# Spectral mixing kernel: another interleaving of the forward jobs, and half of the row differences moved to GpSimd

### What is the reference?

```python
# x: (4, 512, 128, 128), all float32
Z = jnp.fft.rfft2(x, axes=(-2, -1), norm='ortho')        # (4, 512, 128, 65), complex
# 8 groups of 64 channels; w1, w2: complex (8, 64, 64), b1, b2: complex (8, 64)
hr, hi = _complex_linear(Zr, Zi, w1_real, w1_imag, b1_real, b1_imag)
hr = gelu(hr); hi = gelu(hi)                              # exact gelu
yr, yi = _complex_linear(hr, hi, w2_real, w2_imag, b2_real, b2_imag)
yr = _softshrink(yr, 0.01); yi = _softshrink(yi, 0.01)
mask = first 64 rows and first 33 columns of the spectrum
Z_out = jnp.where(mask, y, Z)
y = jnp.fft.irfft2(Z_out, s=(h, w), axes=(-2, -1), norm='ortho')
y = jnp.einsum('oc,bchw->bohw', fuse_w, y)                # (512, 512) over channels
return x + y
```

### Which lines change?

In blocks 1 to 3 (`if cb`), the difference of every even s1 job is made by GpSimd right after its sum; VectorE makes those of the odd jobs. In block 0 VectorE still makes all. A new semaphore counts GpSimd's differences, and the readers wait through `folded`. The order of jobs of blocks 0, 1 and 2 is written anew: the s1 pairs of the next block are spread up to the end of the block, four of the eight pairs from the one before i1 0 on; i1 3 and i0 of a block move behind the next block's first s2 job. The order of the last block is as before.

```diff
-S1_PAIR_BEFORE = (("s2", 0), ("l1", 1), ("l1", 2), ("l1", 3), ("l1", 4), ("l1", 5))
-FIRST_ORDER = (("s1", 2), ("row", 0), ("s1", 6), ("s2", 0), ("s1", 2), ("s2", 1), ("s1", 2), ("l1", 0), ("s2", 2), ("l1", 1), ("l2", 0), ("s1", 2),
-               ("l1", 2), ("l2", 1), ("l2", 2), ("s1", 2), ("t", 0), ("row", 1), ("next", 2), ("s2", 3), ("s2", 4), ("next", 2), ("l1", 3), ("s2", 5),
-               ("next", 2), ("l1", 4), ("l2", 3), ("next", 2), ("l1", 5), ("l2", 4), ("next", 2), ("l2", 5), ("t", 1), ("next", 2))
+FIRST_ORDER = (("s1", 2), ("row", 0), ("s1", 6), ("s2", 0), ("s1", 2), ("l1", 0), ("s2", 1), ("l2", 0), ("s1", 2), ("l1", 1), ("s2", 2),
+               ("l2", 1), ("s1", 2), ("l1", 2), ("s1", 2), ("l2", 2), ("row", 1), ("s2", 3), ("t", 0), ("next", 2), ("l1", 3), ("s2", 4),
+               ("l2", 3), ("next", 2), ("s2", 5), ("l1", 4), ("next", 2), ("l1", 5), ("l2", 4), ("next", 2), ("l2", 5), ("t", 1), ("next", 2),
+               ("i1", 0), ("next", 2), ("t", 2), ("t", 3), ("next", 2), ("i1", 1), ("t", 4), ("next", 2), ("i1", 2))
+LATER_ORDER = (("s2", 0), ("back", 0), ("s2", 1), ("l1", 0), ("next", 2), ("l1", 1), ("l2", 0), ("s2", 2), ("l1", 2), ("l2", 1),
+               ("next", 2), ("l1", 3), ("l2", 2), ("s2", 3), ("s2", 4), ("l1", 4), ("l2", 3), ("next", 2), ("l1", 5), ("l2", 4),
+               ("next", 2), ("t", 0), ("t", 1), ("l2", 5), ("next", 2), ("i1", 0), ("next", 2), ("t", 2), ("t", 3), ("next", 2),
+               ("i1", 1), ("t", 4), ("next", 2), ("i1", 2))
...
-        for stage, j in FIRST_ORDER if cb == 0 else MLP_ORDER:
-            if cb == 0:
+        for stage, j in (FIRST_ORDER, LATER_ORDER, LATER_ORDER, MLP_ORDER)[cb]:
+            if cb < last:
...
+                elif stage == "back":
+                    jobs += last_rows_back(cb - 1)
...
-            if (stage, j) in S1_PAIR_BEFORE:
-                jobs += some_s1(2)
...
-        if cb < last:
-            jobs += some_s1(2)
-            jobs += [("i1", 0, cb), ("i1", 1, cb), ("t", 2, cb), ("t", 3, cb), ("t", 4, cb)]
-            jobs += some_s1(S1_JOBS) + [("i1", 2, cb)] + (last_rows_back(cb) if cb < last - 1 else [])
...
+        def folded(eng, n):
+
+            eng.wait_ge(fold_even, n + 1)
+            if n < S1_JOBS:
+                eng.wait_ge(fold_odd, n + 1)
+            elif n % 2:
+                eng.wait_ge(fold_odd, S1_JOBS + (n + 1 - S1_JOBS) // 2)
+            else:
+                eng.wait_ge(fold_odd_pool, (n - S1_JOBS) // 2 + 1)
...
                     if step % 2 and step + 1 < CB * S1_JOBS:
-                        fold_back(step + 1)
+                        if step + 1 < S1_JOBS:
+                            fold_back(step + 1)
                         fold_back(step + 2)
...
                     nc.gpsimd.tensor_tensor(fold[:, n % FOLDS, 0, :, :], there, back, ALU.add).then_inc(fold_even, 1)
+                    if cb and n % 2 == 0:
+                        nc.gpsimd.tensor_tensor(fold[:, n % FOLDS, 1, :, :], there, back, ALU.subtract).then_inc(fold_odd_pool, 1)
```

More of the change, by code:

```diff
@@ L120, in forward_jobs @@
                 continue
-            if cb == last and (stage, j) in I2_BEFORE:
+            if (stage, j) in I2_BEFORE:
                 jobs.append(("i2", I2_BEFORE.index((stage, j)), cb))
-            if (stage, j) in S1_PAIR_BEFORE:
-                jobs += some_s1(2)
             jobs.append((stage, j, cb))
-            if cb == last and (stage, j) == ("s2", 0):
+            if (stage, j) == ("s2", 0):
                 jobs += last_rows_back(cb - 1)
-        if cb < last:
-            jobs += some_s1(2)
-            jobs += [("i1", 0, cb), ("i1", 1, cb), ("t", 2, cb), ("t", 3, cb), ("t", 4, cb)]
-            jobs += some_s1(S1_JOBS) + [("i1", 2, cb)] + (last_rows_back(cb) if cb < last - 1 else [])
-        else:
+        if cb == last:
             jobs += [("i1", 0, cb), ("i1", 1, cb), ("t", 2, cb), ("t", 3, cb), ("mix", 0, cb), ("t", 4, cb), ("i1", 2, cb), ("i1", 3, cb)]
@@ L272, in spectral_mix @@
         row_x_in, row_out, row_in = sem("row_x_in"), sem("row_out"), [sem(f"row_in{n}") for n in range(2)]
-        fold_even, fold_odd = sem("fold_even"), sem("fold_odd")
+        fold_even, fold_odd, fold_odd_pool = sem("fold_even"), sem("fold_odd"), sem("fold_odd_pool")
         f_w_in, const_in, g_hi_ready, g_ready = sem("f_w_in"), sem("const_in"), sem("g_hi_ready"), sem("g_ready")
@@ L368, in _ @@
                     q = cb * X_CHUNKS + (j + 1) * S1_C // XC - 1 + XB
-                    sp.wait_ge(fold_even, cb * S1_JOBS + j + 1)
-                    sp.wait_ge(fold_odd, cb * S1_JOBS + j + 1)
+                    folded(sp, cb * S1_JOBS + j - 1)
+                    folded(sp, cb * S1_JOBS + j)
                     if q < CB * X_CHUNKS:
@@ L500, in forward_job @@
                     step = cb * S1_JOBS + j
-                    pe.wait_ge(fold_even, step + 1)
-                    pe.wait_ge(fold_odd, step + 1)
+                    folded(pe, step)
                     for i in range(S1_C):
@@ L846, in ask_weights, with negate_weights @@
                 pool.dma_start(mlp_w[:, cb % 2, :, :], mlp[cb, :, :, :]).then_inc(w_in, 16)
-            def negate_weights(cb, folded):
+            def negate_weights(cb, n):
                 w = mlp_w[:, cb % 2, :, :]
                 pool.wait_ge(w_in, cb * 16 + 16)
-                pool.wait_ge(fold_even, folded)
+                pool.wait_ge(fold_even, n)
+                if cb:
+                    pool.wait_ge(fold_odd_pool, (n - S1_JOBS) // 2)
                 if cb:
```

### Where does the old version spend its time?

One profiled execution on the slowest core, in us unless ns is written; L12 is line 12 of the kernel. 1 busy time (PEld: TensorE's weight loads), 2 busy tenths in 40 slices (PEclk: granted clock), 3 DMA queues, 4 the chain that ended last, 5 costly groups with the idle time before them and its releaser, 6 DMA issues.

```text
span 507.4 us, 11192 instructions; the slowest of 8 cores (495.8 to 507.4 us)
## 1 busy us (share of the span) xinstructions
PE 449.5 (89%) x4532; PEld 357.1 (70%) x4532; DVE 362.4 (71%) x658; ACT 192.7 (38%) x370; POOL 187.0 (37%) x157
## 2 busy tenths in 40 slices
PE   3638979679898998988887889999999999999997
PEld 3536777557776667766674557888888888888885
DVE  1618687958668975679877868777777777777762
ACT  1204735524465654657667832111111111111110
POOL 4535436524235243452012014444433333444440
PEclk9957878868888888989999999999999999999999
DMA  8945465549834389383842156999888888876114
GB/s 251 330 157 167 132 195 211 195 183 304 256 132 150 138 271 295 132 267 141 309 150 64 77 167 196 282 330 299 252 245 244 242 251 235 246 229 198 76 73 156
DMA packets 50398, 104.36 MB, mean 206 GB/s; under 512 B 3169, under 2 KB 36651, under 8 KB 42411
## 3 DMA queue, kind: packets, MB, share of 16 engines
q1 hardware_dynamic: 49370, 102.32, 63.1%
q0 software_dynamic: 448, 1.06, 0.7%
q10 hardware_dynamic: 529, 0.27, 0.2%
HBM read 69.94 MB, written 33.69 MB: 204 GB/s over the span
## 4 chain that ended last, share of the span: by engine, by line
PE 69%; DVE 15%; ACT 6%; DMA 6%; issue 2%; POOL 1%; ACTq 0%; SPq 0%; POOLq 0%
PE ps L482 11%; PE ps L484 11%; PE ps L483 11%; PE ps L506 9%; PE ps L548 8%; PE ps L535 7%; PE ps L476 6%; PE ps L584 5%; ACT shrunk L665 5%; DVE modes L753 4%; DVE modes L751 3%; DMA Bw<-rows 2%; DVE fold L799 2%; DMA rows<-row_parts 2%; DVE V L789 1%
## 5 line engine op out<-in xcount | busy, mean ns | idle before, releaser
L841 POOL TENSOR_TENSOR fold<-xbuf 128x512 f32<-128x512 f32 x64 | 92.9, 1470 | 90.6 <-PE ps L506 80.6
L506 PE MATMUL ps<-cst,fold 128*64 128x66 f32 x2048 | 81.5, 247 | 31.5 <-DVE fold L799 19.6
L506 PEld LDWEIGHTS ps<-cst,fold 128*64 128x64 f32 x2048 | 76.5, 160 | 42.0 <-issue 35.0
L482 PE MATMUL ps<-u_hi,fuse_hi 128*128 128x512 f32 x256 | 101.3, 396 | 1.0 <-POOL u_lo L884 1.0
L483 PE MATMUL ps<-u_lo,fuse_hi 128*128 128x512 f32 x256 | 100.7, 393 | 0.0
L484 PE MATMUL ps<-u_hi,fuse_lo 128*128 128x512 f32 x256 | 100.6, 393 | 0.0
L884 POOL TENSOR_TENSOR u_lo<-modes,u_hi 128x512 fp32r<-128x512 f32 x32 | 41.4, 1292 | 86.0 <-ACT u_hi L615 86.0
L884 POOL TENSOR_TENSOR u_lo<-fuse_raw,u_hi 128x512 fp32r<-128x512 f32 x32 | 41.4, 1295 | 83.5 <-ACT u_hi L615 83.5
L799 DVE TENSOR_TENSOR fold<-xbuf 128x512 f32<-128x512 f32 x64 | 57.4, 935 | 8.0 <-DMA xbuf<-xw 8.0
L484 PEld LDWEIGHTS ps<-u_hi,fuse_lo 128*128 128x128 f32 x256 | 48.2, 188 | 10.8
L482 PEld LDWEIGHTS ps<-u_hi,fuse_hi 128*128 128x128 f32 x256 | 48.2, 188 | 9.7 <-issue 1.4
(11 more groups left out here) (59 smaller groups left out, 557.9 us busy)
## 6 DMA issues: line engine op xcount, KB each, us to landing
xbuf<-xw SPq DMA_DIRECT2D x31, 1024.0 KB, 7.3
et<-spill SPq DMA_DIRECT2D x64, 256.0 KB, 4.4
xbuf<-xp SPq DMA_DIRECT2D x16, 1024.0 KB, 9.5
out<-ot_even SPq DMA_DIRECT2D x8, 1024.0 KB, 6.9
spill<-E_hi SPq DMA_DIRECT2D x14, 512.0 KB, 4.7
spill<-E_lo SPq DMA_DIRECT2D x14, 512.0 KB, 6.8
out<-modes SPq DMA_DIRECT2D x7, 1024.0 KB, 7.2
xbuf<-xw SPq DMA_DIRECT2D x2, 512.0 KB, 6.3
```

The costliest lines, as they stand in the source:

```text
L482: mm(mix_out(o), w_hi, u_hi[m % 2][:, k, :], start=(k == 0), stop=False)
L506: last = mm(bank(n, i // 4)[h0:h0 + H // 2, (i % 4) * SN:(i % 4 + 1) * SN], fold[:, step % FOLDS, odd, i, :], f_w[odd], start=True, stop=True)
L841: nc.gpsimd.tensor_tensor(fold[:, n % FOLDS, 0, :, :], there, back, ALU.add).then_inc(fold_even, 1)
```

### How long did it take before?

| | before |
|---|---|
| median of 3 runs | 511.84 us |
| profiled execution | 509.17 us |
| its span, core 2 (slowest) | 507.4 us |
| span of core 5 | 497.8 us |
| TensorE busy | 449.5 us (89%) |
| VectorE busy | 362.4 us (71%) |
| ScalarE busy | 192.7 us (38%) |
| GpSimd busy | 187.0 us (37%) |
| granted TensorE clock, core 2 / core 5 | 0.919 / 0.966 |
| busy of TensorE in 0 to 100 us, core 2 | 70.8 us |
| 100 to 190 us | 80.7 us |
| 190 to 280 us | 78.4 us |
| 320 to 507 us | 183.9 us |

### What happened to the run time?

The edit cost 3.3% of the run time.

The changed kernel takes 527.61 us, the median of 4 runs (519.37 to 539.86); the kernel before, 509.5 us beside it (505.02 to 528.79). The ratio is 1.033, 95% interval 1.017 to 1.050.

A forecast was written before the change was run, and what follows sets the result against it. The prediction took TensorE to bound the kernel, held up by waits for VectorE's differences. Half of 16.8 us, plus 2 for low clock, less 2 for GpSimd slowing VectorE, about 8 us, took 511.8 to 504 us, range 495 to 513.

The forecast's parts named there:

- TensorE is held up by VectorE's in-order work: Stage s1 pairs: TensorE waits for VectorE's difference, queued behind l2's subtractions (1.34 and 1.84 us) and the previous pair's copies (0.77 us).
- Six gaps of 16.8 us: TensorE's idle before s1 pairs on core 5, 60 to 260 us; half was counted as gain, 8.4 us.
- VectorE is relieved of 16 to 25 us: Moving 24 of 64 differences takes that work off VectorE and adds 31 us to GpSimd, none itself on the end's path.
- The new order matters more: Spreading s1 pairs, with transposes and inverse jobs between, gives the differences time; no size of its own.
- About 2 us of low clock: Gain at s1 pairs that run slow after a wait, 3.20 and 3.79 us where an undisturbed one takes 2.09.
- The strongest way to the other side: TensorE waits 0.5 us for GpSimd's folds at most of 24 pairs, VectorE's gaps stay: 520 us; no separate chance given.

### Why was the prediction wrong?

The main cause of the outcome: in channel blocks 1 and 2 the new order puts s2 2 behind l2 0 and s2 3 behind l2 2, right ahead of the l1 job that reads each (l1 2 and l1 4, the latter with only the short s2 4 between). VectorE works in that order, so it copies s2's output out of PSUM only after it has made l2's two subtractions, which themselves wait for ScalarE. TensorE stands idle for 3.3 and 4.2 us in block 1 and 3.3 and 2.1 us in block 2, 12.9 us on core 3 of the profile. With s2 2 put ahead of l2 0 and s2 3 ahead of l2 2 in both blocks, and nothing else changed, the ratio to the kernel before went from 1.033 (1.017 to 1.050) to 1.007 (1.004 to 1.011), and the two blocks, from one block's i0 to the next, from 69.9 and 71.1 us to 61.8 and 61.5 us. The same exchanges in VectorE's order alone, with TensorE's as it was, brought back 4.3 and 5.5 us of the two blocks. The new order without any moved difference had 1.036 (1.032 to 1.041), the moved differences without the new order 0.996 (0.993 to 0.999).

Point by point:

- *TensorE is held up by VectorE's in-order work: a pair's difference stands behind l2's subtractions.* Right, and the same mechanism makes the loss. The prediction read it for one consumer only, the s1 pair that waits for its difference, and did not ask what else stands behind l2's subtractions once the list is rewritten.
- *Six gaps of 16.8 us before s1 pairs on core 5, of which half can be had.* Mis-sized. The sum is right, but the three largest are 6.13, 3.29 and 2.17 us, not 6.13, 2.15 and 2.05; and 12.5 us of it lie before 100 us (3.3, 1.0, 2.1 and 6.1), in block 0, and only 4.3 us in blocks 1 and 2. The move without the new order gained 2.5 us in block 1, 1.7 us in block 2, about 1 in block 0, and 1.7 us of the whole time.
- *VectorE is relieved of 16 to 25 us, GpSimd gets 31 more, none of it on the end's path.* 24 differences at the median of 0.68 us are 16 us; the 25 follows from no row. On the slowest cores VectorE was busy 10 us less: 18 us less for differences, but 7 us more for l2's two subtractions. GpSimd was busy 39 us more, as its differences took 1.66 us on average and not 1.30. GpSimd was no bottleneck in blocks 1 and 2.
- *The new order matters more, because it spreads the s1 pairs and gives the differences time.* This is the step that failed. The order was the change's larger part, but with the opposite sign, and it did not give the differences time either. The table has TensorE's waits between 119 and 265 us, medians of the eight cores in us:

| kernel | s1 for VectorE's difference | l1 for the copy of s2 | ratio |
|---|---|---|---|
| before | 4.3 | 0 | 1 |
| moved differences alone | 0 | 0 | 0.996 |
| new order alone | 10.9 | 12.3 | 1.036 |
| changed: both | 4.8 | 12.2 | 1.033 |
| both, with s2 ahead of l2 | 4.8 | 2.2 | 1.007 |
| new order, with s2 ahead, no moved difference | 10.5 | 2.9 | 1.000 |

  By itself the new order more than doubled the wait that it was to relieve, and the moved differences only took that back. With the waits for the copies mostly gone, the new order without the move was worth nothing measurable (1.000, 0.998 to 1.002). It also took s1 pairs out from between s2 and l1, where they had covered the time that VectorE's copy takes. In the kernel before, TensorE went from s2 3 through an s1 pair to l1 2 without a gap; in the changed one it went from s2 2 to l1 2 through 3.3 us of idle time. Each job moved should have been read with its consumer, not only with the wait that it was to relieve.
- *About 2 us of low clock come back.* The other way. Over blocks 1 and 2 the median granted clock fell from 0.97 to 0.92, and TensorE was busy 115.5 us where it had been busy 110.6; with s2 ahead of l2 it was busy 110.3 us at 0.97 again. So about 5 us of the loss are the same matmuls at the lower of the clock's two levels. Ten microseconds that hold block 2's first gap, core 3 (busy time of TensorE, its weight loads, VectorE, ScalarE and GpSimd, then the granted clock, DMA share and GB/s):

```profile
200.00:210.00 10.00, 6.66 (x64) 4.08 (x62) 3.17 (x4) 3.68 (x9) 0.43 (x1) 0.69 0.59 167
```

  TensorE is idle for 3.34 us there, the granted clock is 0.69 on average of the slice, and the eight matmuls of l1 and l2 that follow take 5.05 us in the chain, where the same eight took 2.62 us after block 1's first gap of the same length. That is 2.4 us on top of a gap of 3.3.
- *The strongest way to the other side: 520 us, because TensorE waits for GpSimd's three operations per pair.* The wrong mechanism. Between 119 and 265 us TensorE waited on no core for GpSimd's folds by the trace. The waits of s1 there that the trace gives to nobody ("issue"; those above 0.5 us are 1.2 us each) end 0.1 us after VectorE's copy of an s1 output, not after an operation of GpSimd, but for one of 1.0 us on core 6. The move cost 0.7% with s2 ahead of l2, and gained or did nothing clear in the other two orders; what of that cost was found, in block 0, is told below. A time in the 520s did come, from a wait that was no rival at all.

### What carries over to other kernels?

When one list of jobs orders all engines, read every moved job in three places: what stands ahead of it on the engine that evicts it, what that in turn waits for, and how far behind stands the job that reads the result. An evicting copy belongs ahead of work that waits for a third engine, not behind it: here two exchanges of neighbours were worth 8 to 10 us in a block, and moving 24 of VectorE's 64 differences to GpSimd under 2 us in all. And test the parts of a change apart: this one had a part that gained 0.4% alone, hidden by one that lost 3.6%.

### What did the runs show of the hardware that was not expected?

A subtraction on VectorE with both inputs in SBUF can be held up by several GpSimd operations in a row, not just by one. In block 0 of the changed kernel, core 3, GpSimd worked off a backlog of folds; its and VectorE's timelines:

```profile
73.82 2.55 POOL L851 TENSOR_TENSOR fold<-xbuf 128x512 f32<-128x512 f32 x2
76.33 1.28 POOL L853 TENSOR_TENSOR fold<-xbuf 128x512 f32<-128x512 f32 x1
77.55 1.27 POOL L851 TENSOR_TENSOR fold<-xbuf 128x512 f32<-128x512 f32 x1
```

```profile
75.02 4.56 DVE L760 TENSOR_TENSOR modes<-shrunk,modes 128x704 f32<-128x704 f32 x1 [1.89 <-ACT shrunk L674]
79.61 0.89 DVE L762 TENSOR_TENSOR modes<-modes,shrunk 128x704 f32<-128x704 f32 x1
```

The same kind of operation on the same shape took 4.56 us and then, with GpSimd silent, 0.89 us. It ended 0.76 us after the last GpSimd operation (77.55 + 1.27 = 78.82 against 79.58), so it seems to have done its work only then, while GpSimd's operations kept their undisturbed 1.3 us. l2's subtraction was held up like this, for 4.0 to 5.2 us, on seven of the eight cores. In other places the two engines took turns instead, at 1.87 us on VectorE and about 1.95 us on GpSimd, and that also where GpSimd had several operations in a row. With s2 ahead of l2, core 3:

```profile
197.24 1.88 DVE L762 TENSOR_TENSOR modes<-modes,shrunk 128x704 f32<-128x704 f32 x1
199.13 1.90 DVE L760 TENSOR_TENSOR modes<-shrunk,modes 128x704 f32<-128x704 f32 x1
```

```profile
198.32 1.96 POOL L853 TENSOR_TENSOR fold<-xbuf 128x512 f32<-128x512 f32 x1
200.24 3.85 POOL L851 TENSOR_TENSOR fold<-xbuf 128x512 f32<-128x512 f32 x2
```

What decides between the two is not shown. Nor is the long hold new with the change: VectorE's differences were held up to 3.8 us in the kernel before.

Around the 4.56 us TensorE stood idle for 4.39 us, before the s1 pair at 81.07 us:

```profile
81.07 3.62 PE L515 MATMUL ps<-cst,fold 128*64 128x66 f32 x64 [4.39 <-issue]
```

The profile names no releaser for it; the pair starts 0.1 us after VectorE's first copy of the pair before (line 775, 80.53 to 80.97 us), which stands behind l2's subtractions. With s2 ahead of l2 (core 3) the long subtraction is the same, and with s2 ahead and all differences on VectorE (core 3, where the line is 755) it is milder:

```profile
78.71 4.54 DVE L760 TENSOR_TENSOR modes<-shrunk,modes 128x704 f32<-128x704 f32 x1 [1.90 <-ACT shrunk L674]
```

```profile
78.11 2.00 DVE L755 TENSOR_TENSOR modes<-shrunk,modes 128x704 f32<-128x704 f32 x1 [2.40 <-ACT shrunk L669]
```

These two kernels differ only in who makes the even differences. In block 0 one of l2's subtractions took 4.0 us or more on five cores of the first and on none of the second, but there too TensorE waited for 3.0 to 3.5 us before the same pair, on every core, for its difference. At the median of the cores TensorE is idle 15.5 us between 45 and 115 us in the first and 14.2 us in the second, so 1.3 of the 3.0 us by which block 0 is longer (its i0 starts at 121.5 against 118.5 us) are found as idle time, and the rest stays open. The backlog forms because GpSimd's queue holds a wait for the block's weights (5.15 us idle until 70.4 us) ahead of the folds of the fifth and later jobs, and with the moved differences six operations come after it for the four buffers, instead of four. That link is read from the timelines; no run moved the weights' wait.

The Trainium skill, page "SBUF — State Buffer", section "Who interferes with whom", says that a VectorE instruction with two SBUF inputs contends with a GpSimd instruction that reads SBUF, and calls the ports that the two share an exclusive lock. The trace agrees that they contend, 1.87 us against 0.89; and the lock can be lost more than once, since 4.56 us span the end of one GpSimd operation and three more.
